# Attention and a mixture of experts on eight cores: spread queries by transfer, a first LayerNorm in three parts, a new order of steps

## The chip, the cores and the metric

The kernel runs on the 8 cores of one Trainium2 chip. Each core gets 16 of the 128 batches (1024 tokens of 128 features); nothing passes between cores. Each core has TensorE (PE), VectorE (DVE), ScalarE (ACT), GpSimd (POOL) and SyncE (SP, which here only issues transfers), one list of instructions each, held together by semaphores. An engine works its list strictly in order. The metric is the device time of the slowest core, in microseconds.

## The reference

```python
x = x + tanh(g_xattn) * attention(layernorm(x), ctx, ctx, mask)   # 16 heads of 8, 64 queries and 64 keys per batch
x = x + tanh(g_ffn) * ffn(layernorm(x))

# attention: projections with biases; softmax(q k / sqrt(8) - 10000 (1 - mask)) v
# ffn: logits = x @ gate_w.T; the 4 best of 16 experts (by logits + bias) get softmax weights g
out = sw2(silu(sw1 x) * sw3 x) + sum_e g[:, e] * w2[e](silu(w1[e] x) * w3[e] x)
```

All 16 experts are computed for all tokens, and g is zero for those not chosen.

## The kernel before

**Tiling.** 1024 tokens are four quarters of 256 tokens (4 batches, 2 tiles of 128 tokens each). Attention goes by quarter, the projections by `PROJ` (quarter 0, quarter 1, quarters 2 and 3 together), the first LayerNorm by `CHUNKS` (two halves), the experts by `CHUNKS` too: `STEPS` = 17 (the shared expert and 16 others) for each half, so f runs from 0 to 33.

**Spread queries.** Scores of four heads come from one matmul with K on the other side, so queries of a group of four heads stand in block-diagonal form in `q_diag`: 98 rows (three terms of fp16 high and low parts, 32 rows each, and two mask rows) by 4 head columns. `q_stack` holds the three terms without the spreading. For quarter 0 it is written by ACT and DVE out of PSUM (`q_fast`), for the later quarters by way of DRAM: q_rest (DVE, low part) -> SP writes `q_scr` -> SP reads it three times into `q_stack` -> DVE, step `diag`, multiplies it by the head mask, four instructions a quarter (L843), into one of two slots of `q_diag`. `k_stack` goes the same way (`k_rest`, `k_stack`).

**Steps of attention.** `scores` b (L508, 8 matmuls a batch), `max` b (DVE, row maxima), `neg` q, `maxT` q (PE transposes the maxima of a quarter, ACT copies them and issues the transfer that puts them into rows 98 and 99 of `q_diag`), `st` n (L525, scores again, transposed and less the maximum), exponentials (ACT, two passes) and the low part (POOL), `pv` n (L544 to L546, 12 matmuls), `norm` t (DVE), residual (POOL). n counts half tiles, 0 to 15. Then `ln2_stats`, `ln2_scale`, `x2T` (L552), `x2_rest`, `logits` (L562), `router`, `gexp`, `gateT`, and `spread` e (a gate row over 128 partitions).

**Steps of the experts.** `up1` f and `up3` f (three matmuls of 512 columns each, L448 to L450), `silu`, `hid` (DVE), gate (POOL, `gated_hid`), `down` f (L434). `y` and `out` bring a half out.

**What sets the order.** `ORDER` is one list of steps, written out by hand as a table. Each engine walks it and emits what it has to do for each step. A step that stands early in it stands early on every engine, SP's transfers among them. `w_high` and `w_rest` split the expert weights into two parts (ACT, then POOL: L963).

Of the kernel before, what the change touches and what calls it, by code (L numbers as in the profile page):

```python
# [52 lines left out]
EARLY = 8  # L53

# [9 lines left out]
    ("ln1_stats", 0), ("ln1_scale", 0), ("ln1_stats", 1), ("k_fast", 0), ("xT", 0), ("w_high", 0),  # L64
    ("q_fast", 0), ("w_rest", 0), ("v", 0), ("q_slow", 1), ("small", 0), ("w_high", 1), ("diag", 0),
    ("scores", 0), ("q_rest", 1), ("w_rest", 1), ("scores", 1), ("max", 0), ("scores", 2), ("max", 1),
    ("scores", 3), ("max", 2), ("w_high", 2), ("k_slow", 1), ("max", 3), ("ln1_scale", 1), ("neg", 0),
    ("maxT", 0), ("w_rest", 2), ("k_rest", 1), ("v_sum", 0), ("v", 1), ("v_sum", 1), ("v_split", 0),
    ("v_split", 1), ("xT", 1), ("q_stack", 1), ("diag", 1), ("k_stack", 1), ("w_high", 3), ("st", 0),
    ("q_slow", 2), ("st", 1), ("st", 2), ("scores", 4), ("scores", 5), ("max", 4), ("scores", 6), ("max", 5),  # L70
    ("scores", 7), ("max", 6), ("st", 3), ("max", 7), ("pv", 0), ("pv", 1), ("neg", 1), ("pv", 2), ("norm", 0),
    ("maxT", 1), ("k_slow", 2), ("pv", 3), ("norm", 1), ("st", 4), ("st", 5), ("k_rest", 2), ("q_rest", 2),
# [4 lines left out]
    ("router", 0, 3), ("v_split", 2), ("router", 0, 4), ("router", 0, 5), ("up3", 0), ("scores", 8),
    ("scores", 9), ("max", 8), ("max", 9), ("gexp", 0), ("up1", 1), ("up1", 2), ("router", 0, 7),
    ("scores", 10), ("scores", 11), ("max", 10), ("max", 11), ("router", 0, 6), ("up3", 1), ("diag", 3),
    ("neg", 2), ("gateT", 0), ("up3", 2), ("max", 12), ("up3", 3), ("spread", 0), ("spread", 1), ("up1", 3),  # L80
    ("spread", 2), ("scores", 12), ("maxT", 2), ("up1", 4), ("scores", 13), ("scores", 14), ("spread", 3),
# [4 lines left out]
    ("spread", 5), ("spread", 6), ("pv", 14), ("pv", 15), ("up1", 7), ("norm", 7), ("spread", 7), ("down", 4),  # L86
    ("ln2_stats", 2), ("down", 5), ("ln2_stats", 3), ("up3", 6), ("up3", 7), ("ln2_scale", 2),
    ("ln2_scale", 3), ("x2_rest", 2), ("x2_rest", 3), ("up3", 8), ("x2T", 2), ("up1", 8), ("up1", 9),
    ("x2T", 3), ("router", 1, 0), ("router", 1, 1), ("router", 1, 2), ("router", 1, 3), ("router", 1, 4),
# [957 lines left out]
```

## Time and profile before

| | |
|---|---|
| time, median of 3 runs | 165.0 us (164.12 to 166.25) |
| time of the profiled execution | 165.41 us |
| its span on the slowest core (core 6) | 163.6 us; the cores lie between 160.0 and 163.6 |
| busy, core 6 | PE 129.7 us (79%), PE weight loads 83.3, POOL 90.1, DVE 88.6, ACT 72.8 |
| chain that ended last | PE 58%, DVE 16%, issue 7%, DMA 6%, ACT 5%, POOL 4% |

The span is the time from the first to the last instruction of the profiled core. Busy shares are averages over stages with different limits; the row of the page that cuts the span in 40 slices shows PE with tenths of 2 to 8 up to about 65 us and with 8 or 9 from about 74 us on. The chain names, step by step backwards, what released the next piece of work.

### The profile page before, as it was taken

How to read it: one execution, taken by the hardware profiler on the slowest of the kernel's cores; microseconds unless marked ns; L12 is line 12 of the kernel's file. 1: busy time of each engine (PE TensorE's matmuls, PEld its weight loads, DVE VectorE, ACT ScalarE, POOL GpSimd, SP SyncE). 2: the span in 40 equal slices, each digit the busy share in tenths (PEclk: the TensorE clock that was granted, in tenths of full speed). 3: DMA queues.
4: the chain of work that ended last, by engine and by line, in shares of the span. 5: the costliest groups of instructions: out<-in, count | busy, mean ns of one | idle time of the engine just before them, and what ended most of it. 6: DMA issues, size and time to landing. Idle time of an engine off the chain costs nothing.

```text
span 163.6 us, 2448 instructions; the slowest of 8 cores (160.0 to 163.6 us)
## 1 busy us (share of the span) xinstructions
PE 129.7 (79%) x763; PEld 83.3 (51%) x763; DVE 88.6 (54%) x260; ACT 72.8 (45%) x135; POOL 90.1 (55%) x91
## 2 busy tenths in 40 slices
PE   5258403668777239988999999999999999999991
PEld 2045203343635127665556677557686467757630
DVE  0237899836749538997425765984153113414401
ACT  3027730169346263983989963214333223404101
POOL 8624593046629570536399894519572655944520
PEclk9999955555559755997899999999999999999999
DMA  3992460040003283000004992000999999101002
...
DMA packets 10605, 14.22 MB, mean 87 GB/s; under 512 B 1082, under 2 KB 6202, under 8 KB 10466
## 3 DMA queue, kind: packets, MB, share of 16 engines
...
q10 hardware_dynamic: 552, 0.82, 2.2%
q8 instruction: 6, 0.10, 0.3%
...
HBM read 12.64 MB, written 1.38 MB: 86 GB/s over the span
## 4 chain that ended last, share of the span: by engine, by line
PE 58%; DVE 16%; issue 7%; DMA 6%; ACT 5%; POOL 4%; SPq 2%; ACTq 1%; POOLq 0%
PE bank L434 18%; PE bank L448 10%; PE bank L449 9%; PE bank L450 9%; DMA x_s<-in_x 6%; DVE q_diag L843 4%; POOL probs_l L969 3%; PE bank L525 3%; PE bank L508 2%; DVE row_max L864 2%; ACT v_h L617 2%; PE bank L481 1%; DVE x L883 1%; DVE q_stack L823 1%; SPq L339 1%
## 5 line engine op out<-in xcount | busy, mean ns | idle before, releaser
L986 POOL TENSOR_TENSOR gated_hid<-hid,gate_b 128x512 f32<-128x512 f32 x32 | 40.8, 1287 | 34.1 <-DVE hid L908 21.4
L908 DVE TENSOR_TENSOR hid<-silu,bank 128x512 f32<-128x512 f32 x32 | 21.8, 685 | 30.3 <-PE bank L450 23.2
L687 ACT ACTIVATE silu<-bank 128x512 f32<-128x512 f32 x34 | 20.2, 598 | 38.0 <-DVE hid L908 21.5
L448 PE MATMUL bank<-x_h,w_h 128*128 128x512 f32 x68 | 32.4, 476 | 0.5 <-DVE hid L908 0.4
L434 PE MATMUL bank<-gated_hid,w_s 128*128 128x512 f32 x68 | 31.8, 597 | 0.0
L449 PE MATMUL bank<-x_h,w_l 128*128 128x512 f32 x68 | 27.7, 407 | 0.0
L450 PE MATMUL bank<-x_l,w_h 128*128 128x512 f32 x68 | 27.5, 405 | 0.0
L969 POOL TENSOR_TENSOR probs_l<-probs,probs_h 128x512 f16<-128x512 f32 x16 | 18.1, 1157 | 2.5 <-ACT probs_h L651 2.5
L434 PEld LDWEIGHTS bank<-gated_hid,w_s 128*128 128x128 f32 x68 | 12.5, 189 | 11.2 <-issue 8.8
L448 PEld LDWEIGHTS bank<-x_h,w_h 128*128 128x128 f32 x68 | 13.3, 196 | 6.3 <-issue 4.1
L508 PE MATMUL bank<-k_stack,q_diag 98*128 98x64 f16 x128 | 7.8, 223 | 9.6 <-DVE q_diag L843 8.7
L449 PEld LDWEIGHTS bank<-x_h,w_l 128*128 128x128 f32 x68 | 13.4, 197 | 3.9 <-issue 1.9
L450 PEld LDWEIGHTS bank<-x_l,w_h 128*128 128x128 f32 x68 | 13.3, 196 | 3.3
L956 POOL TENSOR_TENSOR v_l<-v_s,v_h 64x256 f16<-64x256 f32 (+1 forms) x6 | 5.1, 855 | 14.7 <-ACT v_h L617 14.4
L508 PEld LDWEIGHTS bank<-k_stack,q_diag 98*128 98x128 f16 x128 | 6.2, 117 | 12.8 <-DVE q_diag L843 9.3
L864 DVE TENSOR_REDUCE row_max<-bank 128x8 f32<-128x512 f32 x16 | 10.4, 686 | 3.5 <-PE bank L508 3.5
L963 POOL TENSOR_TENSOR w_l<-gate_b,w_h 128x640 fp32r<-128x640 f32 (+2 forms) x8 | 10.8, 1367 | 2.0 <-ACT w_h L631 2.0
L843 DVE TENSOR_SCALAR q_diag<-q_stack,pack_b_s 98x1024 f16<-98x1024 f16 x16 | 10.4, 713 | 1.7 <-DMA q_stack<-q_scr 1.7
L649 ACT ACTIVATE probs<-bank 128x512 f32<-128x512 f32 x16 | 9.6, 601 | 2.6 <-PE bank L525 1.6
L651 ACT ACTIVATE probs_h<-bank 128x512 f16<-128x512 f32 x16 | 9.7, 605 | 0.0
L935 POOL TENSOR_TENSOR rs<-ve,mhalf 128x2 f32<-128x2 f32 (+1 forms) x6 | 4.8, 808 | 8.2 <-DVE ve L717 8.2
L525 PE MATMUL bank<-q_diag,k_stack 100*64 100x256 f16 x64 | 7.1, 333 | 2.0 <-DMA q_diag<-maxT_s 1.1
...
## 6 DMA issues: line engine op xcount, KB each, us to landing
...
```

The costliest lines, as they stand in the source:

```text
L434: pe.matmul(bank[Y[c]][:, 0:CH], w2_s[:, w, :], gated_hid[f % GATED][:, :], start=(s == 0), stop=(s == STEPS - 1)).then_inc(w2_mm, 1)
L448: pe.matmul(dst[:, :], hi[:, w, :], x2_h[:, at], start=True, stop=False)
L449: pe.matmul(dst[:, :], lo[:, w, :], x2_h[:, at], start=False, stop=False)
L450: pe.matmul(dst[:, :], hi[:, w, :], x2_l[:, at], start=False, stop=True).then_inc(done, 1)
L508: last = pe.matmul(dst[:, at:at + SEQ], q_diag[0:SROWS, n % (2 * QB), g, 2 * jp:2 * jp + 2, :], k_stack[0:SROWS, g, n * SEQ:(n + 1) * SEQ] ...
L525: last = pe.matmul(dst[64 * bb:64 * bb + 64, gg * 256:(gg + 1) * 256], k_stack[:, g, b * SEQ:(b + 1) * SEQ], q_diag[:, b % (2 * QB), g, :, :],
L687: act.activation(silu[n % 2][:, :], bank[h_bank(n, 0)][:, :], ACT.Silu).then_inc(f_silu, 1)
L843: last = dve.tensor_scalar(q_diag[0:SROWS, diag_slot(n), :, j, :], stack_batches(n), head[0:SROWS, j:j + 1], None, ALU.mult)
L864: dve.tensor_reduce(row_max[:, n, :, :], bank[W[n % 2]].rearrange("p (g a n) -> p g a n", g=GROUPS, a=2), AX_X, ALU.max).then_inc(s_max, 1)
L908: dve.tensor_tensor(dst[:, :], silu[n % 2][:, :], bank[h_bank(n, 1)][:, :], ALU.mult).then_inc(f_hid, 1)
L969: pool.tensor_tensor(prob_l[n % RING][:, :], prob[n % RING][:, :], prob_h[n % RING][:, :], ALU.subtract).then_inc(p_lo, 1)
L986: pool.tensor_tensor(gated_hid[n % GATED][:, :], hid[n % 2][:, :], gate_b[:, e, :], ALU.mult).then_inc(f_gated, 1)
```

## The change

1. The first LayerNorm, its transposes and the loads of x go by `PROJ` (quarter 0, quarter 1, quarters 2 and 3), no longer by halves.
2. For quarters 2 and 3 DVE's step `diag` and SP's three `q_stack` transfers are gone. SP writes the projected queries to `head_scr`, laid out so that a row is a row of one head, by four transfers, and reads them straight into the diagonal blocks of `q_diag`, 12 transfers a quarter of 8 rows with 16 runs of 64 fp16 values (128 bytes). The zeros beside the blocks remain from quarters 0 and 1. `scores` of these quarters wait for the 12 transfers.
3. The layout of `q_diag` is slot, group, batch instead of batch, group; `q_stack` keeps 2 quarters. Each transfer of a projection has a semaphore of its own.
4. `ORDER` is rearranged as a whole; the steps `k_fast` and `small` are cut into `mask`, `pick`, `k_fast`, `ones`, `gate_terms` and `bias_v`.
5. A switch `LN2_DVE` for the second LayerNorm is added and left empty.

```diff
-            load_x(0)
-            load_ctx(0)
...
+            load_x(1)
             load_ctx(1)
-            load_x(1)
+            load_x(2)
...
+                    if step == "q_rest" and n == len(PROJ) - 1:
+                        for q in range(*PROJ[n]):
+                            for part in range(2):
+                                at = slice((q - PROJ[0][1]) * QT, (q - PROJ[0][1] + 1) * QT)
+                                sp.dma_start(head_scr[q, part].rearrange("p g n -> g p n"),
+                                             both[:, part, at]).then_inc(d_heads[q], 16)
+                        continue
...
+                if step == "diag" and n >= PROJ[-1][0]:
+                    sp.wait_ge(d_heads[n], 32)
+                    after(sp, st_mm, 2 * QTILES * (n - 1))
+                    for row, part, j in diag_parts():
+                        sp.dma_start(q_diag[row:row + DH, n % 2, :, :, j, :].rearrange("d g b s -> d (g b) s"),
+                                     head_scr[n, part, DH * j:DH * (j + 1)].rearrange("d g n -> d (g n)")
+                                     .rearrange("d (a s) -> d a s", s=SEQ)).then_inc(d_diag[n], 16)
...
+        def diag_parts():
+            return [(32 * r + DH * j, part, j) for r, part in enumerate((0, 0, 1)) for j in range(GH)]
...
-                    pe.wait_ge(q_diagd, n // QB + 1)
+                    if n // QB < PROJ[-1][0]:
+                        pe.wait_ge(q_diagd, n // QB + 1)
+                    else:
+                        pe.wait_ge(d_diag[n // QB], 16 * len(diag_parts()))
...
-                if step == "diag":
+                if step == "diag" and n < PROJ[-1][0]:
...
-                    after(dve, st_mm, 2 * QTILES * (n - 1))
```

In the fences below a row is one group of instructions of an engine's list: line, operation, what is written from what, shape, count. Lines are those of the kernel that the row is from.

DVE ahead of the first spreading of queries (`q_diag`), before: the low parts of K and Q, the constants of the router (`gate_hl`), then the spreading.

```order
L802 SCALAR_TENSOR_TENSOR k_stack<-bank,pack_a_s,k_stack 32x256 x4
L823 SCALAR_TENSOR_TENSOR q_stack<-bank,pack_b_s,q_stack 32x256 x4
L848 MEMSET top 128x8x4
L849 MEMSET biased 128x8x4
L853 MEMSET v_h 64x64 x2
L856 CAST gate_hl<-pack_b_s 128x16
L858 TENSOR_TENSOR gate_hl<-pack_b_s,gate_hl 128x16
L861 TENSOR_SCALAR bv_s<-pack_b_s,tanh_s 128x128
L843 TENSOR_SCALAR q_diag<-q_stack,pack_b_s 98x16x64 x4
```

The same place after the change (L736 to L745 are statistics of x, two parts of them; each stands twice in the list, the second time for four tiles):

```order
L834 SCALAR_TENSOR_TENSOR k_stack<-bank,pack_a_s,k_stack 32x256 x4
L736 BN_STATS st<-x_s 128x6 x2
...
L736 BN_STATS st<-x_s 128x6 x4
...
L896 TENSOR_SCALAR bv_s<-pack_b_s,tanh_s 128x128
L846 SCALAR_TENSOR_TENSOR v_s<-bank,tanh_s,bv_s 128x256 x2
...
L855 SCALAR_TENSOR_TENSOR q_stack<-bank,pack_b_s,q_stack 32x256 x4
L751 TENSOR_SCALAR xn<-x_s,mv,rs 128x128 x6
L873 TENSOR_SCALAR q_diag<-q_stack,pack_b_s 98x16x64 x4
L888 CAST gate_hl<-pack_b_s 128x16
L890 TENSOR_TENSOR gate_hl<-pack_b_s,gate_hl 128x16
```

The two router constants have moved behind the spreading; two parts of the V sums and the normalisation of all remaining tokens have moved ahead of it.

SP's list from the first write of queries to the load of the `down` weights (`w_s`), the difference of before (-) and after (+):

```order
-L371 DMA k_scr<-k_hl 256x1x512
-L371 DMA q_scr<-q_hl 256x1x512
-L380 DMA q_stack<-q_scr 32x4x512 x3
-L380 DMA k_stack<-k_scr 32x4x512 x3
-L385 DMA w_s<-in_w2T 128x2176
...
+L386 DMA k_scr<-k_hl 256x1x512
+L404 DMA q_stack<-q_scr 32x4x256 x3
+L404 DMA k_stack<-k_scr 32x4x256 x3
+L404 DMA k_stack<-k_scr 32x4x512 x3
+L383 DMA head_scr<-q_hl 4x32x256 x4
+L393 DMA q_diag<-head_scr 8x16x64 x24
+L409 DMA w_s<-in_w2T 128x2176
```

The write of K of quarters 2 and 3 now stands ahead of the reads of `q_stack` for quarter 1, and 28 transfers stand where four for the queries of quarters 2 and 3 stood.

PE from the last transposed scores of the first half to the first expert, before (L525 is `st`, L493 `v`, L552 `x2T`, L562 `logits`, L448 to L450 `up1` and `up3`, L508 `scores`; left out: `pv`, more of the logits, more of `up3`):

```order
L525 MATMUL bank<-q_diag,k_stack 64x256 x12
L493 MATMUL bank<-pack_b_s,ctx_s 128x128 x4
L525 MATMUL bank<-q_diag,k_stack 64x256 x4
...
L552 MATMUL bank<-pack_a_s,xn 128x128 x4
L562 MATMUL bank<-gate_hl,x_h 128x32
...
L448 MATMUL bank<-x_h,w_h 128x512
L449 MATMUL bank<-x_h,w_l 128x512
L450 MATMUL bank<-x_l,w_h 128x512
L508 MATMUL bank<-k_stack,q_diag 128x64 x16
```

and after (L552 is now `st`, L535 `scores`, L541 `maxT`, L579 `x2T`, L589 `logits`; left out: `pv`):

```order
L552 MATMUL bank<-q_diag,k_stack 64x256 x16
L535 MATMUL bank<-k_stack,q_diag 128x64 x32
L541 MATMUL bank<-id,neg_max 64x128
...
L552 MATMUL bank<-q_diag,k_stack 64x256 x12
L535 MATMUL bank<-k_stack,q_diag 128x64 x8
L579 MATMUL bank<-pack_a_s,xn 128x128 x2
L535 MATMUL bank<-k_stack,q_diag 128x64 x16
L579 MATMUL bank<-pack_a_s,xn 128x128 x2
L535 MATMUL bank<-k_stack,q_diag 128x64 x8
L552 MATMUL bank<-q_diag,k_stack 64x256 x4
...
L589 MATMUL bank<-gate_hl,x_h 128x32
```

All scores of the second half, `st` 8 to 11, `pv` 8 and 9 and one `maxT` have come ahead of the first logits; before, they stood between the first expert's matmuls.

## Rows read from the trace of the kernel before

**Rows 1.** Stretches: length, busy us by engine (instructions), granted clock, DMA share, GB/s.

```profile
60.78:159.42 98.64, 96.55 (x506) 63.60 (x506) 50.76 (x147) 45.25 (x81) 55.50 (x50) 0.96 0.41 77
60.78:65.20 4.42, 4.42 (x15) 3.51 (x15) 3.72 (x24) 1.76 (x3) 0.00 (x0) 0.50 0.48 197
75.90:78.90 3.00, 3.00 (x19) 2.19 (x17) 1.58 (x3) 1.67 (x4) 1.18 (x1) 0.50 0.02 6
```

**Rows 2.** DVE in order of time, to 36 us: start, us, what [idle before, releaser].

```profile
12.99 0.87 DVE L708 BATCH_NORM_STATS2 st<-x_s 128x6 f32<-128x128 f32 x4 [1.98 <-DMA x_s<-in_x]
...
19.41 1.51 DVE L856 CAST gate_hl<-pack_b_s 128x16 fp32r<-128x16 f32 x1
20.96 1.46 DVE L858 TENSOR_TENSOR gate_hl<-pack_b_s,gate_hl 128x16 fp32r<-128x16 f32 x1
...
22.54 4.22 DVE L843 TENSOR_SCALAR q_diag<-q_stack,pack_b_s 98x1024 f16<-98x1024 f16 x4
...
30.12 1.11 DVE L723 TENSOR_SCALAR xn<-x_s,mv,rs 128x128 f32<-128x128 f32 x4
...
31.86 0.47 DVE L814 SCALAR_TENSOR_TENSOR v_s<-bank,tanh_s,bv_s 128x256 f32<-128x256 f32 x1
...
35.73 2.86 DVE L843 TENSOR_SCALAR q_diag<-q_stack,pack_b_s 98x1024 f16<-98x1024 f16 x4 [1.69 <-DMA q_stack<-q_scr]
```

**Rows 3.** POOL in order of time.

```profile
22.77 3.31 POOL L963 TENSOR_TENSOR w_l<-gate_b,w_h 128x640 fp32r<-128x640 f32 x2 [0.38 <-ACT w_h L631]
...
72.21 1.33 POOL L986 TENSOR_TENSOR gated_hid<-hid,gate_b 128x512 f32<-128x512 f32 x1 [3.77 <-ACT gate_b L682]
```

**Rows 4.** DVE in order of time, from 40 us.

```profile
40.02 1.29 DVE L864 TENSOR_REDUCE row_max<-bank 128x8 f32<-128x512 f32 x2 [1.42 <-PE bank L508]
...
54.51 0.93 DVE L883 TENSOR_TENSOR x<-bank,inv_sum 64x64 f32<-64x64 f32 x4
56.00 0.49 DVE L708 BATCH_NORM_STATS2 st<-x 128x6 f32<-128x128 f32 x2 [0.57 <-POOL x L974]
...
60.55 1.67 DVE L843 TENSOR_SCALAR q_diag<-q_stack,pack_b_s 98x1024 f16<-98x1024 f16 x4
...
72.30 1.28 DVE L870 TENSOR_SCALAR neg_max<-row_max 128x32 f16<-128x32 f32 x1
```

**Rows 5.** SP's queue in order of time: start and us of issuing.

```profile
6.36 1.71 SPq L344 DMA_DIRECT2D gate_b<-in_w3T  x1
...
32.52 1.58 SPq L380 DMA_DIRECT2D q_stack<-q_scr  x3
34.15 1.38 SPq L380 DMA_DIRECT2D k_stack<-k_scr  x3
```

**Rows 6.** PE in order of time.

```profile
44.81 2.05 PE L486 MATMUL bank<-ctx_s,pack_b_s 128*128 128x512 f32 x2 [0.82 <-DVE x L883]
...
47.13 1.06 PE L525 MATMUL bank<-q_diag,k_stack 100*64 100x256 f16 x8
...
50.81 0.19 PE L544 MATMUL bank<-v_h,probs_h 128*128 128x34 f16 x1
...
51.10 0.18 PE L546 MATMUL bank<-v_h,probs_l 128*128 128x34 f16 x1
...
60.78 0.36 PE L562 MATMUL bank<-gate_hl,x_h 128*128 128x32 f32 x1 [1.02 <-DVE x_l L895]
```

**Rows 7.** DMA between 44.3 and 47.3 us, in 40 slices: busy tenths, packets.

```profile
DMA  0000000000000000111111000000000000000000
...
DMA packets 66, 0.02 MB, mean 5 GB/s; under 512 B 66, under 2 KB 66, under 8 KB 66
```

**Rows 8.** Chain that ended last: start, us, what.

```profile
75.49 0.64 PE bank L508 x16
...
79.58 0.56 PE bank L525 x8
...
160.42 0.79 DVE x_s L913 x2
```

More of the change, by code:

```diff
@@ L63 @@
 ORDER = [
[L64 to L72, printed above, removed]
[3 rows of a table removed]
-    ("logits", 0), ("diag", 2), ("up1", 0), ("router", 0, 0), ("router", 0, 1), ("router", 0, 2),
@@ L77 @@
[L77 to L81, printed above, removed]
@@ L82 @@
-    ("max", 13), ("up1", 5), ("max", 14), ("scores", 15), ("max", 15), ("neg", 3), ("up3", 4), ("st", 8),
[3 rows of a table removed]
[L86 to L89, printed above, removed]
@@ new lines @@
+    ("maxT", 0), ("k_rest", 1), ("v", 2), ("k_rest", 2), ("v_sum", 2), ("q_stack", 1), ("diag", 1),
+    ("v_split", 2), ("xT", 2), ("st", 0), ("k_stack", 1), ("q_slow", 2), ("st", 1), ("st", 2), ("k_stack", 2),
+    ("scores", 4), ("q_rest", 2), ("scores", 5), ("max", 4), ("scores", 6), ("w_high", 3), ("max", 5),
+    ("scores", 7), ("max", 6), ("st", 3), ("max", 7), ("diag", 2), ("neg", 1), ("maxT", 1), ("pv", 0),
+    ("pv", 1), ("w_rest", 3), ("pv", 2), ("norm", 0), ("pv", 3), ("norm", 1), ("st", 4), ("st", 5), ("st", 6),
@@ new lines @@
+    ("st", 7), ("scores", 8), ("diag", 3), ("scores", 9), ("max", 8), ("scores", 10), ("max", 9),
+    ("scores", 11), ("max", 10), ("max", 11), ("neg", 2), ("maxT", 2), ("ln2_stats", 0), ("pv", 4), ("pv", 5),
+    ("pv", 6), ("norm", 2), ("pv", 7), ("w2_load", 0), ("ln2_scale", 0), ("norm", 3), ("ln2_stats", 1),
+    ("st", 8), ("st", 9), ("st", 10), ("scores", 12), ("max", 12), ("ln2_scale", 1), ("x2T", 0),
+    ("scores", 13), ("scores", 14), ("max", 13), ("x2T", 1), ("max", 14), ("scores", 15), ("x2_rest", 0),
@@ new lines @@
+    ("st", 11), ("x2_rest", 1), ("pv", 8), ("max", 15), ("pv", 9), ("logits", 0), ("neg", 3), ("norm", 4),
+    ("up1", 0), ("router", 0, 0), ("maxT", 3), ("router", 0, 1), ("router", 0, 2), ("up3", 0), ("up1", 1),
+    ("router", 0, 3), ("down", 0), ("pick", 0), ("router", 0, 4), ("router", 0, 5), ("pv", 10), ("gexp", 0),
[3 rows of a table added]
+    ("spread", 4), ("down", 1), ("ln2_stats", 2), ("ln2_stats", 3), ("up3", 4), ("spread", 5), ("spread", 6),
+    ("up1", 5), ("down", 2), ("up3", 5), ("ln2_scale", 2), ("down", 3), ("ln2_scale", 3), ("x2T", 2),
@@ new lines @@
+    ("up1", 6), ("x2_rest", 2), ("up1", 7), ("x2T", 3), ("x2_rest", 3), ("up3", 6), ("up3", 7), ("logits", 1),
+    ("up1", 8), ("router", 1, 0), ("up1", 9), ("router", 1, 1), ("router", 1, 2), ("router", 1, 3),
+    ("router", 1, 4), ("router", 1, 5), ("gexp", 1), ("up3", 8), ("up3", 9), ("up3", 10), ("down", 4),
+    ("down", 5), ("spread", 7), ("up1", 10), ("down", 6), ("down", 7), ("up1", 11), ("up1", 12),
+    ("router", 1, 6), ("router", 1, 7), ("up3", 11), ("up3", 12), ("up3", 13), ("down", 8), ("down", 9),
[8 rows of a table added]
@@ L101 @@
+    ("down", 31), ("down", 32), ("down", 33), ("out", 0), ("y", 1), ("out", 1),
 ]
@@ L475, in _ @@
                     dst = take(M, xT_c, n + 1)
-                    for i, t in enumerate(tiles(CHUNKS[n])):
+                    for i, t in enumerate(tiles(PROJ[n])):
                         last = pe.transpose(dst[:, i * 128:(i + 1) * 128], xn[:, t, :], ident)
@@ L651, in _ @@
                     act.activation(prob_h[n % RING][:, :], bank[st_bank(n)][:, :], ACT.Exp, scale=SCALE).then_inc(p_exp, 1)
-                if step == "ln2_scale":
-                    act.wait_ge(xT_t, chunk_of(n) + 1)
-                    act.wait_ge(ln_shift, n + 1)
+                if step == "ln2_scale" and n not in LN2_DVE:
+                    act.wait_ge(xT_t, proj_of(n) + 1)
+                    act.wait_ge(ln_shift, 1 + sum(i not in LN2_DVE for i in range(n)))
                     for t in tiles((n, n + 1)):
@@ L700, in _ @@
             dve.memset(warm[:, :], 0.0).then_inc(z_warm, 1)
-            n_ln = [0]
+            n_ln, ln_at = [0], {}
             def statistics(which, part, src):
                 n_ln[0] += 1
+                ln_at[which, part] = n_ln[0]
                 ts = tiles(part)
@@ L890, in _ @@
                     ts = tile_slice((n, n + 1))
-                    dve.tensor_scalar(neg_mean[:, ts], mv[:, 1, ts, 0], -1.0, None, ALU.mult).then_inc(ln_neg, 1)
+                    if n not in LN2_DVE:
+                        dve.tensor_scalar(neg_mean[:, ts], mv[:, 1, ts, 0], -1.0, None, ALU.mult).then_inc(ln_neg, 1)
+                if step == "ln2_scale" and n in LN2_DVE:
+                    dve.wait_ge(xT_t, proj_of(n) + 1)
+                    normalise(1, (n, n + 1), x1, x2, ln2_x2[n])
                 if step == "x2_rest":
```

92 lines of the change are left out of this document (52 added, 40 removed), and 24 rows, old and new, of the table ORDER.

## The prediction

> **What bounds the kernel now.** I read the page's slices first, then PE, DVE, POOL and SP in order of time, then the stretches. There are two regimes. From the first logits to the end of the last `down` PE is busy 96.55 of 98.64 us; 4.42 + 3.00 us of that run at a granted clock of 0.50, which is 1.2 GHz, the rest at 2.4 GHz, so half of 7.42, 3.7 us, is lost to the clock, and 2.1 us to idling [rows 1]. Here a microsecond of PE's work is a microsecond of the span. Before 60.78 PE waits for chains through other engines; there added PE work is free where it fills a wait, and a wait costs what it moves the first logits. So two numbers decide: when the first logits start (60.78 before [rows 6], call it L), and how much PE work is left behind them.
>
> **The change, part by part.**
>
> *Opening.* DVE is the engine that the first `scores` wait for. The last part of x lands at 12.99, with the same bytes ahead of it as before [rows 2]. From about 14.0, when the low parts of K are done, DVE has this ahead of the first spreading: statistics of two parts, 2.4 (0.87 for four tiles, about 0.6 for what follows, then half and again); two V sums at 0.47, 0.9; bias and memsets, 0.9, estimated; low parts of Q, as long as those of K, 1.7, estimated; six normalisations at 0.28, 1.7. That is 7.6 and a start at 21.6, against 22.54. The two router constants, 1.51 + 1.46, now stand behind [rows 2].
>
> The four spreadings took 4.22 us there, 1.67 at 60.55 [rows 2, 4]. During the first POOL ran the weight remainders [rows 3]; during the second it had nothing to do. Likewise a 32-column `neg` took 1.28 us from 72.30, while POOL worked from 72.21 to 73.54 [rows 3, 4]. The Trainium skill (SBUF — State Buffer, section Who interferes with whom) says that DVE's two-port instructions and GpSimd's exclude one another for a whole instruction; the trace agrees. In the new order ACT makes the first high weight parts only after the second `xT`, so POOL starts its remainders around 23.5 and the spreading has it alone: done at 23.3, not 26.8. The router constants come behind it and now meet POOL: 0.3 us if they slip in, 3.0 if both wait as before; I take 1.3. The first maxima are then 2.9 us earlier.
>
> *Quarter 1.* The K projection of quarters 2 and 3, 2.05 us [rows 6], now stands ahead of the first `maxT`, and its write ahead of the three reads of `q_stack` in SP's queue. SP comes to these reads when DVE has done `k_rest` 2: PE is through with both K projections at 29.8, ACT's copy, DVE's remainder and the write's issue add some 2.0 by my estimate. That gives 31.8, against 32.52 [rows 5]. From there it is 3.2 us, as before, to the second spreading [rows 2, 5], which meets POOL again (2.86 taken). Of 2.9 us gained, 1.5 remain at `scores` 4, which also had two `st` ahead of it until now.
>
> *Second half of attention to the front.* `st` 4, at 47.13 before, no longer has the 2.05 us projection ahead of it [rows 6]: about 44.9. The exponentials pace the rest; `st` 7 ends about 47.9, where `pv` 4 began at 50.81. Gain so far 2.9.
>
> *Small transfers.* SP writes the heads from 38.8 to 40.8 and can start the 12 reads of quarter 2 at 41.8, when they landed and `st` 3 is past. No row shows such a read. Bound from below and taken: 0.46 to 0.53 of issuing each, three for 1.38 or 1.58 [rows 5]. From above: 1.71, the dearest row, with the queue full of loads [rows 5]. As size goes, the nearest row is the maxima's: 64 runs of 256 bytes (66 packets with the completions) pass in 6 slices of 0.075 us with 0.1 to 0.2 of the 16 engines busy [rows 7], so some 15 ns a packet on two or three engines. A read of 128 runs has twice that many and lies under its 0.45 us of issue if it has five engines or more. So 5.4 us of issue and 1.5 to land: 48.7 for quarter 2, 0.9 after PE wants it. Quarter 3 starts when `st` 7 is past and the queue free, lands at 55, and PE wants it at 57.8, after the `st` and exponentials ahead of it. It is hidden, with 2.8 us in hand. A rule of the Trainium skill speaks against the change (DMA: Bandwidth & Descriptors, section Why a DMA increments its semaphore by 16 and not by 1): a transfer uses the largest number of engines up to 16 that divides the outermost sizes of both sides, so 8 here, and all 24 the same 8. The maxima's share of 0.1 to 0.2 agrees. At 15 ns the 16 runs on an engine take 0.24 us, still under the issue.
>
> DVE loses eight spreadings, two times 1.67 [rows 4], which stood beside PE's work. I cost that gain at nothing.
>
> *What is inserted ahead of L.* After `scores` 8 at 48.8 come four maxima at 0.65 [rows 4], and `neg` and `maxT` stand ahead of `pv` 4: PE gets there at 52.8 with everything else ready since 49. DVE then does statistics of quarter 0 (1.5) and two `norm` (0.26 and 0.93 each [rows 4], 1.2): 56.4, and the residual makes it 56.85 for the second `ln2_stats`, 56.00 before [rows 4]. From there to the logits it was 4.8 us; PE's `scores` 13 to 15, `st` 11, `pv` 8 and 9 stand among it and add 1.1. **L = 62.8**, 2.0 later.
>
> *What leaves the region behind L*, at full clock: eight `scores` at 0.32 [rows 8], 2.56; four `st` at 0.28 [rows 8], 1.12; two `pv`, twelve matmuls from 50.81 to past 51.10 [rows 6], 0.32 each, 0.64; a `maxT`, 0.13. **Minus 4.45.** The wait for `neg` 2 and `maxT` 2, with the second stretch at 1.2 GHz right behind it (1.5 lost [rows 1]), leaves too; new waits appear for `st` 12 (maxima through ACT and a transfer), `gateT` and `pv` 15, some 2 us, as idle as before. The clock should come up earlier, PE being busier from 57.8, and may fall again in the new waits. I take **minus 1.0** of the 5.8 lost.
>
> *End.* `out` 0 goes from the middle to the end: two more additions, 0.79 [rows 8], half behind ACT's last copies, less PE time in the middle: **plus 0.1**.
>
> **Sum:** 2.0 - 4.45 - 1.0 + 0.1 = -3.35. Span 163.6 - 3.35 = 160.25; 1.8 us lie around it, so 162.05 against this execution's 165.41. The median of the runs is 165.0, 0.4 below: **161.7**.
>
> **Rivals.**
>
> *A, the moved work is paid back ahead of L* (0.27). DVE and PE are strictly in order and now each wait for the other in front of L. If both router constants wait out POOL (1.7 more), and `neg` 0 and `neg` 2 each meet a POOL instruction of 1.1 (0.85 each lost, as at 72.30), L goes up by 3.4 and nothing is gained: 165.1. For it: POOL has a row of remainders just there. Against: whether they meet is a matter of fractions of a microsecond.
>
> *B, the clock is kept* (0.12). If both stretches at 0.50 vanish, 3.7 are saved instead of 1.0: 159.0. Against: L still follows a sparse time on PE.
>
> *C, the small transfers are late* (0.12), the case on the other side. Let a read cost p. Quarter 3 is whole at 41.8 + 24p + 1.5, and PE wants it at 57.8: from p = 0.60 on each 0.1 moves L by 2.4 us. The gain is gone at 0.74, and at about 0.88 the kernel is 2% slower. At 1.1, midway between the 0.5 and 1.7 of [rows 5], it is 12 us: 174. `x2T` 0 stands behind `scores` 12 in PE's list, so nothing gets past. Against it: a read moves a quarter of the bytes of a `q_stack` read.
>
> *D, the change does what I say* (0.49): 159.5 to 163.5.
>
> **Numbers.** A measurement of this kernel can tell about 2% from no change: faster is below 161.7, slower above 168.3. Faster: B, and a little over two thirds of D, whose errors (the opening, the clock) lie more on the side of a smaller time: 0.12 + 0.34 = 0.46. Slower: most of C, 0.10, and 0.02 of A. Same: 0.42. Range 158 to 166: it takes in D, B and A but for their outermost ends (0.06), and leaves out C, 0.12.
>
> **What would show it.** Right: first spreading near 21.6 and under 2.5 us long; SP's 24 reads of 128-byte runs at about 0.45 to 0.55 each, no wait of PE for them above 1 us; first logits near 62.8; from there to the last `down` some 93 us. Wrong: a PE wait of several microseconds for `q_diag` from DMA (C); first logits past 65 with DVE instructions of 1 to 3 us on tiny tiles (A); a granted clock of 1.00 right from the logits (B). If DVE's list turns out to be held up in the opening by the V sums (which wait for ACT's tanh and PE), the first step falls.

## The result, and the profile after

The changed kernel takes **166.21 us** (median of 7 runs, 165.44 to 178.22) where the kernel before takes 164.17 in the same session (7 runs, 162.96 to 166.25). The ratio is **1.0105, 95% interval 1.006 to 1.015**: 1% slower, where 161.7 us, 2% faster, was predicted. The profiled execution has a span of 163.8 us on its slowest core (core 5; the others 162.3 to 163.6), 162.7 as the mean of its eight cores, where before has 161.2. Some executions fall into a slower state in which cores are granted a lower clock (the 178.22 has 0.72 to 0.81 on cores 0 to 3 where cores 4 to 7 have 0.83); medians here and below are over all runs, ratios leave such executions out.

The prediction hangs on two numbers, so they come first. L is the start of the first logits; the window is what lies between L and the end of the last `down`. Both were read on every core.

| | before | predicted | after |
|---|---|---|---|
| L, mean of 8 cores (lowest to highest) | 59.6 (58.2 to 60.8) | 2.0 later | 67.0 (66.5 to 68.2), **7.4 later** |
| window, mean | 97.4 | 5.45 shorter | 91.1, **6.3 shorter** |

The gain behind L came, and a little more; L came 5.4 us later, against the mean of before, than predicted. 1.2 of these 5.4 are a matter of the starting point: the prediction set out from core 6 of before, whose L is 60.8. The page of after (core 5): three rows of its 40 slices (4.1 us each), the chain, and two rows of its groups.

```profile
PE   5298068462851566998999999999999999999991
...
PEclk9999956965555555558999999999999999999999
DMA  4981731461211116100028960000865798300004
...
PE 61%; DVE 13%; SPq 11%; DMA 9%; issue 2%; ACT 1%; POOL 0%; DVEq 0%; ACTq 0%
...
L535 PE MATMUL bank<-k_stack,q_diag 98*128 98x64 f16 x128 | 9.0, 239 | 10.6 <-DMA q_diag<-head_scr 4.6
...
L873 DVE TENSOR_SCALAR q_diag<-q_stack,pack_b_s 98x1024 f16<-98x1024 f16 x8 | 6.7, 896 | 3.3 <-DMA q_stack<-q_scr 3.3
```

"SPq 11%" was 2% before: SyncE issuing transfers is now a good part of the chain. `scores` (L535) wait for the small transfers. The DMA row at 45 to 60 us has tenths of 1: the engines that move the data are nearly idle. PE runs at 0.50 of its clock (1.2 GHz) from the tenth slice to the eighteenth without a break.

The window, beside [rows 1] (length, PE busy, ..., granted clock, DMA share, GB/s):

```profile
68.18:159.06 90.88, 89.87 (x404) 60.14 (x400) 40.51 (x128) 37.79 (x69) 49.73 (x45) 0.96 0.36 71
68.18:75.70 7.52, 7.52 (x26) 5.13 (x23) 4.53 (x30) 3.55 (x7) 1.57 (x2) 0.52 0.01 2
```

PE idles 1.0 us in it instead of 2.1. It starts with 7.5 us at about half clock, so 3.6 us are lost to the clock, as on core 6 of before (3.7).

SyncE's queue, core 5, beside [rows 5]:

```profile
26.09 0.64 SPq L386 DMA_DIRECT2D q_scr<-q_hl  x1
28.96 1.18 SPq L386 DMA_DIRECT2D k_scr<-k_hl  x2
30.18 1.65 SPq L404 DMA_DIRECT2D q_stack<-q_scr  x3
31.87 2.79 SPq L404 DMA_DIRECT2D k_stack<-k_scr  x6
40.16 2.40 SPq L383 DMA_DIRECT2D head_scr<-q_hl  x4
43.49 16.98 SPq L393 DMA_DIRECT2D q_diag<-head_scr  x24
60.51 0.56 SPq L409 DMA_DIRECT2D w_s<-in_w2T  x1
```

The 24 small reads take 17 us back to back, 0.70 from one to the next. The chain shows the same, piece by piece (start, us, what), with quarter 3's last read landing 4.1 us after its issue began; the 1.1 MB load of `w_s` is issued right behind it:

```profile
44.25 0.69 SPq L393
44.98 0.66 SPq L393
45.68 0.66 SPq L393
...
59.81 4.07 DMA q_diag<-head_scr
```

DVE, core 5, beside [rows 2]; and GpSimd (POOL) beside it, [rows 3]:

```profile
21.16 1.67 DVE L873 TENSOR_SCALAR q_diag<-q_stack,pack_b_s 98x1024 f16<-98x1024 f16 x4
22.74 0.16 DVE L888 CAST gate_hl<-pack_b_s 128x16 fp32r<-128x16 f32 x1
22.94 0.18 DVE L890 TENSOR_TENSOR gate_hl<-pack_b_s,gate_hl 128x16 fp32r<-128x16 f32 x1
...
27.07 1.47 DVE L907 SCALAR_TENSOR_TENSOR neg_max<-row_max,neg_max 128x32 f16<-128x32 f32 x1
...
34.45 5.02 DVE L873 TENSOR_SCALAR q_diag<-q_stack,pack_b_s 98x1024 f16<-98x1024 f16 x4 [3.27 <-DMA q_stack<-q_scr]
```

```profile
23.54 7.94 POOL L1005 TENSOR_TENSOR w_l<-gate_b,w_h 128x384 fp32r<-128x384 f32 x6 [4.34 <-ACT w_h L658]
31.44 3.87 POOL L998 TENSOR_TENSOR v_l<-v_s,v_h 64x256 f16<-64x256 f32 x4
35.39 3.80 POOL L1011 TENSOR_TENSOR probs_l<-probs,probs_h 128x512 f16<-128x512 f32 x3
```

The first spreading is as predicted (21.16, 1.67 us), and the router constants slip in. But POOL's remainders (`w_l`) then stand beside `neg` 0, and its low parts of V and of the probabilities beside the second spreading, which takes 5.02 us.

PE's waits ahead of L, core 5, [rows 6]:

```profile
46.37 1.06 PE L552 MATMUL bank<-q_diag,k_stack 100*64 100x256 f16 x8 [0.49 <-DMA q_diag<-maxT_s]
...
53.80 1.04 PE L535 MATMUL bank<-k_stack,q_diag 98*128 98x64 f16 x16 [3.90 <-DMA q_diag<-head_scr]
...
63.93 0.61 PE L535 MATMUL bank<-k_stack,q_diag 98*128 98x64 f16 x8 [0.72 <-DMA q_diag<-head_scr]
```

### The profile page after: what moved, and what is told of

The parts are those of the page before. It is cut to its first block, busy times and chain, and to the rows that moved or that the text cites. A ratio compares the mean times of both kernels' runs of the same rounds, so it can differ in the third digit from the quotient of the medians.

```text
span 163.8 us, 2472 instructions; the slowest of 8 cores (162.3 to 163.8 us)
## 1 busy us (share of the span) xinstructions
PE 129.6 (79%) x763; PEld 85.4 (52%) x763; DVE 82.7 (50%) x254; ACT 69.6 (43%) x134; POOL 89.5 (55%) x92
## 4 chain that ended last, share of the span: by engine, by line
PE 61%; DVE 13%; SPq 11%; DMA 9%; issue 2%; ACT 1%; POOL 0%; DVEq 0%; ACTq 0%
PE bank L458 18%; PE bank L472 11%; PE bank L473 10%; PE bank L474 10%; SPq L393 9%; DVE q_diag L873 4%; DMA x_s<-in_x 3%; DMA q_diag<-head_scr 2%; PE bank L488 2%; PE bank L535 2%; DMA q_stack<-q_scr 2%; DMA head_scr<-q_hl 2%; PE bank L602 1%; PE bank L552 1%; DVE xn L751 1%
## 5 line engine op out<-in xcount | busy, mean ns | idle before, releaser
L472 PE MATMUL bank<-x_h,w_h 128*128 128x512 f32 x68 | 33.4, 491 | 0.0
L458 PE MATMUL bank<-gated_hid,w_s 128*128 128x512 f32 x68 | 32.4, 599 | 0.0
L1011 POOL TENSOR_TENSOR probs_l<-probs,probs_h 128x512 f16<-128x512 f32 x16 | 18.6, 1186 | 14.5 <-ACT probs_h L678 14.4
L458 PEld LDWEIGHTS bank<-gated_hid,w_s 128*128 128x128 f32 x68 | 13.0, 193 | 9.9 <-issue 8.2
L535 PE MATMUL bank<-k_stack,q_diag 98*128 98x64 f16 x128 | 9.0, 239 | 10.6 <-DMA q_diag<-head_scr 4.6
L535 PEld LDWEIGHTS bank<-k_stack,q_diag 98*128 98x128 f16 x128 | 7.3, 127 | 13.9 <-DVE q_diag L873 5.8
L552 PE MATMUL bank<-q_diag,k_stack 100*64 100x256 f16 x64 | 8.2, 374 | 6.4 <-DMA q_diag<-maxT_s 3.6
L552 PEld LDWEIGHTS bank<-q_diag,k_stack 100*64 100x64 f16 x64 | 3.5, 135 | 9.7 <-issue 5.2
L873 DVE TENSOR_SCALAR q_diag<-q_stack,pack_b_s 98x1024 f16<-98x1024 f16 x8 | 6.7, 896 | 3.3 <-DMA q_stack<-q_scr 3.3
```

The source lines that it names most:

```text
L458: pe.matmul(bank[Y[c]][:, 0:CH], w2_s[:, w, :], gated_hid[f % GATED][:, :], start=(s == 0), stop=(s == STEPS - 1)).then_inc(w2_mm, 1)
L472: pe.matmul(dst[:, :], hi[:, w, :], x2_h[:, at], start=True, stop=False)
L535: last = pe.matmul(dst[:, at:at + SEQ], q_diag[0:SROWS, n // QB % 2, g, n % QB, 2 * jp:2 * jp + 2, :], k_stack[0:SROWS, g, n * SEQ:(n + 1) ...
L552: last = pe.matmul(dst[64 * bb:64 * bb + 64, gg * 256:(gg + 1) * 256], k_stack[:, g, b * SEQ:(b + 1) * SEQ], q_diag[:, b // QB % 2, g, b % ...
L873: last = dve.tensor_scalar(q_diag[0:SROWS, n % 2, :, :, j, :], stack_batches(n), head[0:SROWS, j:j + 1], None, ALU.mult)
L1011: pool.tensor_tensor(prob_l[n % RING][:, :], prob[n % RING][:, :], prob_h[n % RING][:, :], ALU.subtract).then_inc(p_lo, 1)
```

## The experiments

All changes are against the changed kernel; only the two fences of e3 and e8 show `ORDER` against that of before. Ratios are to the kernel before, with their 95% intervals; L and the window are means over the eight cores of the profiled execution.

| kernel | median us | ratio | L | window |
|---|---|---|---|---|
| after | 166.21 | 1.0105 [1.006, 1.015] | 67.0 | 91.1 |
| e1 DVE spreads | 164.61 | 1.0002 [0.9964, 1.004] | 66.0 | 91.0 |
| e2 one read of 12 | 164.21 | 0.9875 [0.9768, 0.9982] | 63.7 | 91.1 |
| e3 old order | 163.76 | 0.9908 [0.9863, 0.9953] | 57.9 | 97.2 |
| e4 filler | 165.88 | 1.0062 [1.0025, 1.0099] | 67.4 | 91.1 |
| e5 q_stack first | 163.84 | 0.9975 [0.9929, 1.0021] | 64.8 | 91.1 |
| e6 and V later | 163.16 | 0.9932 [0.9885, 0.9979] | 63.9 | 91.2 |
| e7 long runs | 166.81 | 1.0137 [1.0033, 1.0241] | 65.7 | 91.3 |
| e8 old order, DVE spreads | 164.41 | 0.9989 [0.9946, 1.0033] | 58.7 | 97.5 |
| e9 hybrid | 162.57 | 0.9771 [0.9654, 0.9889] | 62.5 | 91.5 |
| e10 e6 with DVE | 163.59 | 0.9902 [0.9815, 0.9989] | 64.3 | 91.1 |
| e11 hybrid, w_s early | 161.29 | 0.9772 [0.97, 0.9844] | 62.6 | 91.1 |
| e12 both away | 160.07 | 0.9706 [0.9623, 0.9789] | 61.4 | 91.1 |

e2, e7 and e12 leave most of the small reads into `q_diag` out or send them elsewhere, so that it holds wrong values, and only their time is looked at. The ratios of e2 and e9 rest on two runs each. The window hardly moves within one order. Everything below is decided ahead of L.

### What the transfers do, and what the order does: e1 to e3

e1 lets DVE spread quarters 2 and 3 again, in the new order:

```diff
-    ("q_rest", 2),
+    ("q_rest", 2), ("q_stack", 2),
...
-    ("diag", 3), ("scores", 9),
+    ("scores", 9),
...
-                if step == "diag" and n < PROJ[-1][0]:
+                if step == "diag":
```

> The changed kernel with one part undone: queries of quarters 2 and 3 go through q_scr and q_stack again and DVE spreads them (step diag ahead of scores 8, and behind neg 2); order, LayerNorm parts and all else as changed. Theory 1 (the small transfers' issuing, 0.70 us each instead of the 0.45 to 0.53 I took, makes the first logits late): PE's wait ahead of scores 8 shrinks from 3.9 us to about 1 or none, first logits at 63 to 65 instead of 66.6 to 68.2, time 162 to 163.5. Theory 2 (the new order itself costs what it gains; the transfers are hidden by other waits): first logits within 1 us of the changed kernel, time 165.5 to 167.

Measured: 1% faster than the changed kernel, L at 66.0. That is neither theory's value. PE's wait for quarter 2 is gone and `scores` 8 come 1.7 us earlier as a mean, of which 1.0 reaches L; behind them DVE has the fourth spreading, 1.67 us, between `neg` 2 and the statistics of the second LayerNorm. And a new wait stands ahead of `scores` 8: `st` 4 wait 1.8 to 3.4 us for their maxima (0.5 to 0.9 in after), beside reads of `q_stack` for two quarters at once. So e1 says what this way of undoing the transfers brings, not what the transfers cost; e2 says that.

e2 keeps the transfers' place and waits and issues one read of each twelve:

```diff
-                    for row, part, j in diag_parts():
+                    for row, part, j in diag_parts()[:1]:
```

> The changed kernel with 11 of the 12 reads of each quarter left out (so most of the spread queries of quarters 2 and 3 are zero or stale; work of all engines but SP stays the same). It prices the reads alone. Theory 1: scores 8 start within 0.5 us of the end of st 7, first logits about 4 us earlier than in the changed kernel, time 161.5 to 163. Theory 2: first logits move by less than 1 us, time within 1 us of 166.

Measured: L 3.3 us earlier, 63.7, and `scores` 8 at 48.7 on core 0, without a wait for `q_diag` on any core. 3.3 us is what the length of twelve reads costs.

e3 puts the transfers and the LayerNorm in three parts into the order of before, the 24 reads right behind `k_stack` 2:

```diff
-    ("q_stack", 2), ("k_stack", 2), ("w2_load", 0),
+    ("k_stack", 2), ("diag", 2), ("diag", 3), ("w2_load", 0),
```

> The small transfers and the LayerNorm in three parts, but the table of steps of before (the reads stand right behind the third k_stack in SP's queue, so they have about 10 us more than they need for quarter 2). Theory 1: with the reads hidden the transfers cost nothing and DVE is rid of 3.3 us in the stretch where PE is the bound: 163 to 165, as before or a little better. If it is over 166, the transfers cost by themselves, wherever they stand (through DMA traffic or later K rows of quarters 2 and 3).

Measured: 0.9% **faster** than before. PE on core 0 (`scores` 4, the first logits, `scores` 10):

```profile
35.07 1.03 PE L534 MATMUL bank<-k_stack,q_diag 98*128 98x64 f16 x16
...
56.47 0.36 PE L588 MATMUL bank<-gate_hl,x_h 128*128 128x32 f32 x1 [1.02 <-DVE x_l L934]
...
70.58 0.41 PE L534 MATMUL bank<-k_stack,q_diag 98*128 98x64 f16 x8 [2.21 <-DMA q_diag<-head_scr]
```

In that order the same 17 us of reads (50.5 to 67.4) lie beside experts, and only 2.2 us of wait show on this core, 1.3 or less on the seven others. The new order asks for them at once.

### The clock: e4

Fourteen matmuls without use fill PE's waits from `scores` 8 to `scores` 12.

```diff
+                for _ in range(fills.get((step, n), 0)):
+                    pe.matmul(bank[0][:, :], ..., start=True, stop=True)
```

> The changed kernel with 14 needless matmuls of 512 columns (fp16, as the warm-up's) in PE's list where it waits ahead of the logits: 8 ahead of scores 8, 2 ahead of the third maxT, 2 ahead of st 8, 1 ahead of st 10, 1 ahead of scores 12. Question: does TensorE run at 1.2 GHz until 76 us because it was idle before? Theory 3: yes, so with the waits filled the granted clock is 1.00 at or before the first logits and up to 3.7 us come back: 162.5 to 164.5. Rival: the clock does not follow PE's idling, it rises at the same place, and the time stays at 166 or grows by up to 1 us.

Core 0 of e4, then of after, in stretches of 10 us (the second number is PE busy, the one ahead of the DMA share the granted clock):

```profile
50.00:60.00 10.00, 8.23 (x97) 4.30 (x93) 4.82 (x18) 2.03 (x6) 4.03 (x5) 0.67 0.16 26
60.00:70.00 10.00, 9.29 (x89) 6.13 (x88) 6.97 (x27) 7.44 (x15) 6.50 (x9) 0.50 0.41 119
70.00:80.00 10.00, 9.33 (x58) 5.51 (x59) 5.41 (x33) 5.99 (x12) 2.15 (x3) 0.69 0.01 2
```

```profile
50.00:60.00 10.00, 4.69 (x87) 3.94 (x89) 6.01 (x23) 1.46 (x4) 3.29 (x5) 0.50 0.16 26
60.00:70.00 10.00, 8.80 (x86) 6.08 (x82) 6.85 (x29) 6.84 (x14) 6.26 (x8) 0.50 0.35 116
70.00:80.00 10.00, 9.32 (x83) 6.08 (x83) 4.88 (x28) 7.57 (x15) 3.45 (x3) 0.79 0.01 3
```

On cores 0, 2, 4 and 6 the clock rose to 0.67 in the filled 10 us and was back at 0.50 in the next 10, with PE busy for 9.2 to 9.7 us of them; cores 1, 3, 5 and 7 stayed at 0.50 in the filled 10 us, and three of them rose (0.67 to 0.89) in the next. So the clock answers to the filling, against the rival, but it does not come up for good. The time is 0.4% less than after's, with intervals that overlap, and L is no earlier (67.4). What the clock costs ahead of L stays open.

### SyncE's order and GpSimd's neighbours: e5, e6

In the changed order SyncE comes to quarter 1's `q_stack` reads behind both writes of K. e5 moves them, on SyncE alone:

```diff
-    ("maxT", 0), ("k_rest", 1), ("v", 2),
+    ("maxT", 0), ("q_stack", 1), ("k_rest", 1), ("v", 2),
-    ("v_sum", 2), ("q_stack", 1), ("diag", 1),
+    ("v_sum", 2), ("diag", 1),
```

> The changed kernel, with the three reads of q_stack for quarter 1 issued ahead of both writes of K's late halves, on SyncE alone; nothing else moves. In the changed kernel they go out at 30.0 (core 0), behind both of those writes, and quarter 1's spreading starts at 35.5. Theory Q (SyncE's order costs quarter 1 its head start): they go out near 28.0 as soon as q_scr has landed, the spreading starts near 33.5, scores 4 come at 36.5 to 37 instead of 38.4, the first logits 1.0 to 1.5 us earlier than 67.0: 164.9 to 165.4 where the changed kernel has 166.2. Rival P (the spreading then meets GpSimd's 2.4 us low parts of V and is held, as 5.0 us on core 5): spreading starts at 33.5 but takes 4 to 5 us; scores 4 gain less than 0.5 and the time stays at 166. Rival R: the K projections land later and scores 4 wait for k_stack instead.

Core 0 of before, of after and of e5: SyncE's reads, the second spreading, `scores` 4.

```profile
30.38 1.58 SPq L380 DMA_DIRECT2D q_stack<-q_scr  x3
...
34.53 2.25 DVE L843 TENSOR_SCALAR q_diag<-q_stack,pack_b_s 98x1024 f16<-98x1024 f16 x4 [2.62 <-DMA q_stack<-q_scr]
...
37.24 1.03 PE L508 MATMUL bank<-k_stack,q_diag 98*128 98x64 f16 x16
```

```profile
30.03 1.58 SPq L404 DMA_DIRECT2D q_stack<-q_scr  x3
...
35.53 2.77 DVE L873 TENSOR_SCALAR q_diag<-q_stack,pack_b_s 98x1024 f16<-98x1024 f16 x4 [3.54 <-DMA q_stack<-q_scr]
...
38.36 1.03 PE L535 MATMUL bank<-k_stack,q_diag 98*128 98x64 f16 x16 [1.21 <-DVE q_diag L873]
```

```profile
27.61 1.29 SPq L404 DMA_DIRECT2D q_stack<-q_scr  x3
...
31.60 2.08 DVE L873 TENSOR_SCALAR q_diag<-q_stack,pack_b_s 98x1024 f16<-98x1024 f16 x4
...
35.40 0.64 PE L535 MATMUL bank<-k_stack,q_diag 98*128 98x64 f16 x16
```

One step moved on one queue gives `scores` 4 3.0 us on core 0 and 2.5 as the mean of the eight cores, more than the 1.4 to 1.9 expected, L 2.2 us, and 1.3% of the time (1.0105 to 0.9975). In after, the gain of the opening (first `scores` at 22.5 as a mean, 25.3 before) was gone by `scores` 4: 38.7 against 38.0. On three cores of e5 the spreading still meets GpSimd, as rival P said: 4.2 to 4.8 us on cores 3, 6 and 7 against 2.1 to 2.6 on the others.

e6 moves GpSimd's (and ScalarE's) part of V out of its way:

```diff
-    ("diag", 1), ("v_split", 2), ("xT", 2),
+    ("diag", 1), ("xT", 2),
...
-    ("norm", 1), ("st", 4),
+    ("norm", 1), ("v_split", 2), ("st", 4),
```

> As the run before it, and the low parts of V of quarters 2 and 3 (ScalarE's copies and GpSimd's two subtractions, 2.4 us) stand behind norm 1 and not right behind quarter 1's spreading. Theory P (GpSimd's instructions beside the spreading hold DVE): the second spreading falls from 2.8 to 5.0 us to under 2.4 us on every core, and scores 4 are 0.5 to 2 us ahead of the run before, first logits too: 164.0 to 165. Rival: the spreading overlaps the low parts of the probabilities anyway, or its length comes from DVE alone: no change against the run before.

The spreading takes 1.67 to 2.57 us on the eight cores (2.08 to 4.82 in e5), `scores` 4 come 1.1 us earlier as a mean, and L is 63.9, 0.9 earlier. The expected "under 2.4 on every core" was a little too low. The intervals of the two times overlap.

### What a small read costs: e7

The same 24 reads of 16 KB, 22 of them to a place where each row is one run:

```diff
+        aside = sb("aside", [KROWS, 2, GROUPS, QT], F16)
...
+                        sp.dma_start(aside[row:row + DH, n % 2, :, :].rearrange("d g n -> d (g n)"),
+                                     head_scr[n, part, DH * j:DH * (j + 1)].rearrange("d g n -> d (g n)"))
```

> The changed kernel with the same 24 reads of 16 KB, but 11 of each 12 go to a place that nobody reads, where each of their 8 rows is one run of 2048 bytes and not 16 of 128 (so the low terms and three heads of q_diag for quarters 2 and 3 hold old values; only the time is looked at). The waits are kept. Theory N (a read's time on SyncE goes by its number of runs): 0.3 to 0.45 us each instead of 0.66 to 0.70; quarter 2 whole near 49.5 instead of 53.5, first logits at 63.7 to 65, total 164.3 to 165. Theory T (it is a price by transfer, or of the 8 engines that it uses): still 0.62 to 0.70 each, first logits at 67, total 166.

SyncE and PE, core 0:

```profile
43.26 4.10 SPq L394 DMA_DIRECT2D aside<-head_scr  x11
47.40 0.72 SPq L397 DMA_DIRECT2D q_diag<-head_scr  x1
49.66 3.65 SPq L394 DMA_DIRECT2D aside<-head_scr  x11
53.35 0.69 SPq L397 DMA_DIRECT2D q_diag<-head_scr  x1
54.08 0.45 SPq L413 DMA_DIRECT2D w_s<-in_w2T  x1
```

```profile
60.09 1.06 PE L556 MATMUL bank<-q_diag,k_stack 100*64 100x256 f16 x8 [4.70 <-DMA q_diag<-maxT_s]
```

With 8 runs instead of 128, same bytes, a read takes 4.10 / 11 = 0.37 and 3.65 / 11 = 0.33 us, half of 0.72 and 0.69 beside it. Over the eight cores the long-run reads take 0.33 to 0.55 us, 0.43 as a mean, and the short-run one 0.68 to 0.73. The destination changed with them, but the bytes, the rows and the count did not, so the price lies in the runs (theory N), if not as a constant. The forecast of the *time* fell: the load of `w_s` now goes out at 54.08, 0.2 us after ScalarE began to copy the maxima of quarter 2 (53.87), and `st` 8 comes 6.2 us after that copy began. On cores 2, 3 and 4, where the load goes out 1.1 to 1.8 us after the copy began, it is 2.6 to 2.9 us, but on cores 5 and 7, with 1.5 and 1.8, 4.1 and 3.4. Also this execution had `scores` 4 late (39.2, a 4.6 us wait for the second spreading), and its cores spread from 158.8 to 167.6 us; so of e7 only the issue times are used.

### The old order with nothing but the LayerNorm: e8

The order of before with the opening's LayerNorm steps of e3; DVE spreads everything.

```diff
-    ("ln1_stats", 1), ("k_fast", 0), ("xT", 0),
+    ("ln1_stats", 1), ("ln1_scale", 1), ("ln1_stats", 2), ("mask", 0), ("pick", 0), ("k_fast", 0), ("xT", 0), ("xT", 1),
```

> The kernel before with only the first LayerNorm in its new parts (first spreading earlier) and the old order of the rest; DVE does all spreadings, no small transfer. It is the version of e3 without the transfers. If e3's gain over the kernel before (0.9%) is the opening's: 163.5 to 164, ratio about 0.99, first logits near 57.5. If it is the transfers' (eight spreadings less on DVE): 164.9, ratio 1.00, first logits near 59.5. My value: three quarters from the opening, 0.993.

No difference to before in time (0.9989, interval over 1), L 0.9 earlier. My value, three quarters of e3's gain from the opening, is not borne out by the times; they give the larger share to the transfers, where their reads are hidden, but the intervals of e3 and e8 still touch, and by L the opening has half (0.9 of e3's 1.7).

### A version that beats both: e9 to e11

e9 is e6 with quarter 2 spread by DVE and quarter 3 by transfers; e10 is e6 with both by DVE; e11 is e9 with the load of `w_s` moved ahead of `st` 4.

```diff
-                if step == "diag" and n >= PROJ[-1][0]:
+                if step == "diag" and n == 3:
...
-    ("scores", 8), ("diag", 3),
+    ("diag", 2), ("scores", 8), ("diag", 3),
```

> The changed kernel with the reads of q_stack early and the low parts of V late (as e6), and quarter 2 spread by DVE again (three reads of 64 KB and one write in place of its twelve small reads), quarter 3 by transfers. Where SyncE's 12 reads stand on the path (0.70 us each, PE waits 3.4 to 4.4 us for quarter 2) they go, and quarter 3's 12 are hidden: first logits at 60 to 61.5 where e6 has 61.7 to 65.9 (mean 64.0), behind them 91.2 as before: 160 to 161.5 us, ratio to the kernel before about 0.975. Rival: the load of w_s or the reads of quarter 3 delay the maxima's transfer of quarter 2 and st 8 waits for it (as in e7, 4.7 us): then 163.

> As the run before it, but quarter 3 too is spread by DVE: no small transfer at all. It costs DVE 1.7 us ahead of neg 2 or beside it, as in e1. If quarter 3's transfers are hidden and save this, the hybrid is 0.5 to 1.7 us faster; if DVE's spreading stands in one of its waits for PE, both are the same within 0.3 us. My value 161.5, ratio 0.98.

> The hybrid with the load of w_s (1.1 MB, 5.2 us) ahead of st 4 and so ahead of quarter 3's reads on SyncE. If that load delays the maxima's transfer of quarter 2 in the hybrid, st 8 waits 1 to 4 us less here and the first logits are as much earlier. If it lies clear of it, no change; and if it now collides with the maxima of quarter 1 or with quarter 3's reads, st 4 or scores 12 wait longer. My value: 0.5 us faster than the hybrid.

e9 is 2.3% faster than before (the interval reaches from 1.1 to 3.5%) and 3.3% faster than the changed kernel; e11 has the same ratio, from four runs. Its early load does what it should on each core (from ScalarE's copy of the maxima to `st` 8 it is 2.6 to 3.1 us on all eight, where core 0 of e9 with the load 0.7 us behind the copy has 4.1), but L stays where it was. In e9 L is 62.5, not 60 to 61.5: DVE's third spreading takes 3.0 to 5.3 us on the eight cores, beside GpSimd's work, where it took 1.67 before. Core 0 of e9, DVE, then GpSimd:

```profile
43.76 4.78 DVE L879 TENSOR_SCALAR q_diag<-q_stack,pack_b_s 98x1024 f16<-98x1024 f16 x4 [1.58 <-DMA q_stack<-q_scr]
```

```profile
43.23 2.44 POOL L1004 TENSOR_TENSOR v_l<-v_s,v_h 64x512 f16<-64x512 f32 x2
45.75 3.80 POOL L1017 TENSOR_TENSOR probs_l<-probs,probs_h 128x512 f16<-128x512 f32 x3
```

e10, without any transfer, has L at 64.3, 1.8 later, and the intervals of the two times overlap. The 1.8 is not DVE's fourth spreading: `scores` 8 already come 2.2 us later in e10 (49.5 and 47.3 as means), as the third spreading waits for the reads of `q_stack`, on core 0 until 46.2, where e9 starts it at 43.8. These reads bring two quarters at once in e10, with the load of `w_s` issued behind them at 42.0; which of the two delays them was not tried. That quarter 3's transfers, with 8.5 us to themselves, are a gain over a spreading by DVE is not shown by this pair.

### Both causes away at once: e12

e5 and e2 together.

> The changed kernel with both suspected terms of my sum taken away at once: the reads of q_stack ahead of both K writes (as e5), and eleven of each twelve small reads left out (as e2; q_diag then holds old values in quarters 2 and 3, only the time is looked at). If the two add up (first logits from 67.0, 2.2 of it by the first and 3.3 by the second), the first logits come at 61 to 62, 91 us are left behind them, and the time is 160 to 161, ratio to the kernel before about 0.975: the sum of the prediction (162.05 in its execution) with its two mis-sized terms repaired. If one cause hides behind the other (the small reads are no longer waited for because something else comes last, or the maxima's transfer of quarter 2 waits behind the load of w_s as in e7), they don't add, the first logits stay at 63 to 64 and the time at 162 to 163.

L 61.4, time 160.07, ratio 0.9706: they add (2.2 + 3.3 = 5.5 of 67.0 leaves 61.5). On core 0 `scores` 8 and `st` 8:

```profile
46.06 1.03 PE L535 MATMUL bank<-k_stack,q_diag 98*128 98x64 f16 x16
...
52.95 1.06 PE L552 MATMUL bank<-q_diag,k_stack 100*64 100x256 f16 x8 [1.13 <-DMA q_diag<-maxT_s]
```

## Why the prediction was wrong

By its own steps:

- **Opening: right as far as the first maxima, wrong behind them.** 21.16 and 1.67 us measured on core 5, 21.6 and 1.67 predicted; the first `scores` come 2.8 us earlier as a mean, 2.9 predicted; the router constants cost 0.3, not 1.3. But POOL's remainders, which run without a gap from 23.5 to 31.4, meet `neg` 0: its second instruction has 32 columns and took 1.47 us there; it took 0.19 on core 0 of before, where POOL was idle. The sum leaves that out; only rival A has it.
- **Quarter 1, the first term that was mis-sized: 0.8 us.** The prediction saw that the reads of `q_stack` stand behind the write of `k_rest` 2, put them at 31.8 and `scores` 4 at 37.9 (core 6's 39.4 less 1.5). They came at 30.0, and yet `scores` 4 came at 38.7 as a mean. From the issue to the spreading it took 4.8 us as a mean, and the spreading 3.8 (5.02 on core 5), where 3.2 and 2.86 had been copied from core 6. That core's 3.2 was the short case: on six cores of before it was 4.1 to 4.4. e5 prices the place in SyncE's list at 2.5 us for `scores` 4 and 2.2 for L, more than the 1.4 that the prediction let this quarter lose.
- **Small transfers, the second, and the dear one: 3.3 us.** The issue of a read was taken from the row of `q_stack`, 0.46 to 0.53; it measured 0.66, 0.70 with the gap. The reads were to start at 41.8; they start at 42.7 as a mean, 43.5 on core 5. From there to `scores` 8 it takes 10.2 us (12 x 0.70 = 8.4 and 1.8 to land) where 6.9 was predicted, so these come at 52.9 and not at 48.8: a wait of 3.4 to 3.9 us where 0.9 was predicted. e2 prices the reads at 3.3 us of L. Rival C had the mechanism, but for quarter 3; its wait was 0.7 and quarter 2's was the dear one. By the rival's own rule 0.70 a read spends 2.4 of the 3.35 us of gain, and the term above did the rest.
- **What was inserted ahead of L: right in its sum.** From `scores` 8 to L it is 14.1 us, 14.0 predicted. With both mis-sized terms away, L is 61.4 - 59.6 = 1.8 us later than before (e12); the prediction less its 0.9 us of wait says 1.1.
- **The starting point.** L was added to core 6's 60.8, the latest of the eight, whose mean is 59.6. Measured from there L missed by 4.2 us (67.0 against 62.8), of which 4.1 were there at `scores` 8.
- **What leaves the region behind L**, -4.45 for the moved work and -1.0 for idling and clock: measured -6.3 together, but not by these parts. As means of the cores, idling fell from 1.6 to 1.1 us and the loss to the clock rose from 3.3 to 3.7, so the -1.0 came to -0.1. The clock did not come up earlier, and the second stretch at 1.2 GHz that was to vanish stands on core 6 of before alone. The rest, -6.2 where -4.45 was predicted, was not taken apart; that the total is nearer than its parts is luck.
- **End**: 163.8 - 159.06 = 4.7 us on core 5 against 163.6 - 159.42 = 4.2 on core 6 of before, so +0.5 and not +0.1; as means +0.3. The means add up: 7.4 - 6.3 + 0.3 is within 0.1 of the 1.5 us between the mean spans.

The failing step is thus the sum ahead of L, by two of its terms: the price of a small read above all, and quarter 1's reads. Rival A ("DVE and PE wait for each other in front of L") and C each held a part of the truth (`neg` 0 met POOL as A has it, `neg` 2 and the router constants did not); that they could come together was left out, since each was counted on its own.

Two rules of the Trainium skill bear on this. By the Trainium skill (DMA: Bandwidth & Descriptors, section Why a DMA increments its semaphore by 16 and not by 1) the four writes of the heads, whose outermost size is 4, run on 4 of the 16 engines; the DMA share on core 5 from 41.0 to 43.4 us is 0.23, which agrees. The same section says that one descriptor moves one contiguous run. e7 shows what that means for issuing: a read of 8 rows with 16 runs each takes 0.68 to 0.73 us to issue, and one with a single run per row 0.33 to 0.55. By the Trainium skill (SBUF — State Buffer, section Who interferes with whom) a DVE instruction with two inputs in SBUF contends with a GpSimd instruction that reads SBUF. The second instruction of `neg` 0, at 1.47 us beside the remainders and 0.19 without them, agrees, and so do the maxima, which read PSUM and keep their 0.69 us in the same stretch.
